# A Mamba block with a ternary feed-forward on one core: the last product a half-step earlier, with its high and low parts interleaved

## The chip, the core and the metric

One core of one Trainium2 chip runs the whole program. The core has a matrix engine (TensorE, PE in the profile), a vector engine (VectorE, DVE), an activation engine (ScalarE, ACT), GpSimd (POOL) and a queue engine that issues most transfers (SyncE, SP). Each runs its own list of instructions in order and is held only by semaphores. The metric is the device time of one execution in microseconds (us). The kernel before takes 1459.09 us, the median of three runs (1458.7 to 1459.52).

## The reference

Two blocks follow each other over x of shape (2, 2048, 256), all in float32:

```python
x = x + layernorm(mamba(layernorm(x)))
x = x + layernorm(ffn(layernorm(x)))

# mamba(x), d_inner 512, 16 states, conv 4, dt_rank 16
h = rmsnorm(x) * norm_w;  u, z = split(h @ in_proj.T)
uc = silu(conv_b + causal_conv4(u, conv_w))
dt, Bm, Cm = split(uc @ x_proj.T);  dt = softplus(dt @ dt_proj.T + dt_b)
# for each state n:  S[t] = exp(dt * A_n) * S[t-1] + dt * uc * Bm_n ;  y += C_n * S
out = ((y + uc * D) * silu(z)) @ out_proj.T + x

# ffn(x), hidden width 1024, w* and h* hold -1, 0 and 1
h = silu((x @ w1.T) * s1) * ((x @ w2.T) * s2)
h = gelu((h @ h1.T) * sh1);  h = gelu((h @ h2.T) * sh2)
out = (h @ w3.T) * s3
```

## The kernel before

**Chunks and rounds.** The 4096 tokens are cut into 16 chunks of 256. The program has 16 rounds, one for each chunk, written out by `iterate`, and a closing part of its own. In round c four things run beside each other, each for another chunk: the scan of chunk c, the head of chunk c+1 (norms, in_proj, convolution, dt), the tail of chunk c-1 (out_proj, norms, w1, w2, h1) and the end of chunk c-2 (h2, w3, the last norm). So the head is in rounds 0 to 14, the tail in rounds 1 to 15 and the end in rounds 2 to 15; rounds 2 to 14, thirteen of them, have all four.

**Half-steps.** A round has 32 half-steps `hs`, two for each of the 16 states. What stands in a half-step, on each engine, is written by hand in that engine's `body`, and sets the order of its instructions. The scan itself takes in each state n:

- POOL `front`: S = X times the row of B (L592), then the carried state is added (L595, step `dBu{n}`). The product for state n stands in half-step 2n-3. It writes one of three S buffers, so it waits until PE has turned state n-3.
- ACT `front` (L1310): exp into `dA[0]` in the even half-step and `dA[1]` in the odd one, for the state after the one that VectorE scans. There is one `dA` of each kind, so the exp for state n+1 waits until VectorE has scanned the same half of state n.
- DVE `back` (L1730): the scan of one half of S, at the start of every half-step.
- PE `turn` (L808): S is transposed into `sT[0]` or `sT[1]`. The turns of state n-1 stand at the start of half-steps 2n and 2n+1.
- DVE `gather` (L1744): acc += C times `sT`, right behind the scan.

**The head** has the convolution: ACT forms its base (`cbase`, L1390, four instructions in half-step 14), and DVE adds three taps (L1764, four instructions each) in half-steps 16, 17 and 18.

**The end.** float32 is kept by splitting each activation into a rounded high part `Ghi` and a remainder `Glo`, so each product with weights is two matmuls. In half-step 11 ACT applies gelu to the two halves of the h2 result (L1503), rounds them into `Ghi` (L1509, steps `hi2_0` and `hi2_1`), and loads another table (L1527). POOL forms `Glo` (L662, `lo2_0` in half-step 12, `lo2_1` in 13). PE's `last_product` in half-step 15 multiplies with `w_3`: for each 128 tokens eight matmuls with `Ghi` (L979), then eight with `Glo` (L983). ACT copies the result to `o` (L1530, half-step 16), POOL scales it (L686, half-step 16), DVE takes its statistics (half-step 18).

**The tail** has w1 and w2 (`branch` on PE, half-steps 16, 17, 18 and 20), read by ACT (L1471, half-steps 16 and 17); then ACT's `silus` in half-step 18, which loads the silu table (L1438), applies silu four times and loads the other table back (L1447).

Branches on `some_lo` are for weights that the rounded format does not hold. They are not taken here; the weight pieces that SyncE streams belong to them alone.

## Time and profile before

| | us |
|---|---|
| median of three runs | 1459.09 |
| the profiled execution's own time | 1458.7 |
| its span, first to last instruction | 1456.9 |
| DVE busy | 1308.3 (90%) |
| PE busy (matmul) | 1280.5 (88%) |
| ACT busy | 1197.1 (82%) |
| POOL busy | 1135.3 (78%) |
| mean granted TensorE clock | 0.946 of full speed |

A row of the timeline reads: start, duration, engine, line, operation, output<-input, how many instructions were merged, and in brackets how long the engine stood idle before it and who released it. Durations of neighbours overlap by about 0.1 us, so for a sequence the distance from start to start counts. The chain that ended last is followed back from the last instruction and shows at each time the piece of work that everything after it waited for.

### The profile page before, as it was taken

Reading aid. Unit: us, or ns where it says so; the run is one execution under the profiler, and the core shown is the slowest. Engines: PE = TensorE matmul, PEld = TensorE weight load, DVE = VectorE, ACT = ScalarE, POOL = GpSimd, SP = SyncE. Lnnn points to the kernel's source line nnn. Section 1 sums busy time; section 2 is a strip of 40 time slices with the busy share of each in tenths; the row PEclk is TensorE's granted clock in tenths of the full one; section 3 lists DMA queues with packets and bytes.
Section 4 is the critical chain, followed back from the end, with each engine's and each line's share of the span. In section 5 each row is a group of like instructions: output and inputs, shape, how many; then the busy total and the mean of one; then the engine's idle time right before and its main releaser. Section 6 shows DMA issues by size and latency. Waiting matters only on the chain.

```text
span 1456.9 us, 27022 instructions
## 1 busy us (share of the span) xinstructions
PE 1280.5 (88%) x9264; PEld 1171.0 (80%) x9264; DVE 1308.3 (90%) x1993; ACT 1197.1 (82%) x2605; POOL 1135.3 (78%) x1351
## 2 busy tenths in 40 slices
PE   6556789899998999899998989999899989898897
PEld 4244588798988989798897889888898979888797
DVE  6999998999999998999999899999999899998842
ACT  6555688989898888989888898989888898987753
POOL 4746778888888888888888888888898888788620
PEclk8576899999999989999999999999999999999999
DMA  7400111110111111110111111011111110010100
GB/s 276 156 17 30 43 26 38 39 39 24 46 31 42 35 39 38 38 35 27 45 32 46 38 39 39 24 43 34 39 39 39 38 38 31 24 47 24 31 4 17
DMA packets 39168, 63.21 MB, mean 43 GB/s; under 512 B 5248, under 2 KB 19456, under 8 KB 38928
## 3 DMA queue, kind: packets, MB, share of 16 engines
q10 hardware_dynamic: 18944, 33.83, 7.4%
q1 hardware_dynamic: 19984, 26.02, 5.6%
q8 instruction: 170, 2.79, 0.8%
q14 instruction: 70, 0.57, 0.1%
HBM read 55.38 MB, written 4.46 MB: 41 GB/s over the span
## 4 chain that ended last, share of the span: by engine, by line
PE 36%; DVE 22%; ACT 20%; POOL 10%; issue 9%; DMA 2%; SPq 0%; ACTq 0%; DVEq 0%; POOLq 0%
DVE S L1730 8%; PE fP L784 7%; PE fP L785 7%; DVE acc L1744 6%; PE sT L808 5%; POOL S L592 5%; POOL Glo L662 4%; ACT dA L1310 4%; PE fP L772 3%; PE hP L772 3%; ACT Rw L1471 2%; ACT Rw L1438 2%; ACT Ghi L1479 2%; PE hP L951 2%; PE fP L983 2%
## 5 line engine op out<-in xcount | busy, mean ns | idle before, releaser
L592 POOL TENSOR_TENSOR S<-X,Bs 128x1024 f32<-128x1024 f32 x255 | 609.6, 2391 | 131.0 <-PE sT L808 99.5
L1730 DVE TENSOR_TENSOR_SCAN S<-dA,S 128x512 f32<-128x512 f32 x512 | 620.1, 1211 | 45.7 <-POOL S L595 22.8
L1310 ACT ACTIVATE dA<-delta,A 128x255 f32<-128x255 f32 x1024 | 444.6, 469 | 172.5 <-DVE S L1730 171.8
L808 PE MATMUL sT<-ident,S 128*128 128x128 f32 x2048 | 323.7, 285 | 93.3 <-DVE acc L1744 88.6
L784 PE MATMUL fP<-Ghi,w_h 128*128 128x256 f32 x1512 | 380.5, 291 | 0.4 <-ACT Rw L1497 0.4
L785 PE MATMUL fP<-Glo,w_h 128*128 128x256 f32 x1512 | 363.7, 279 | 0.0
L1744 DVE SCALAR_TENSOR_TENSOR acc<-sT,CT,acc 128x512 f32<-128x512 f32 x480 | 347.0, 726 | 13.0 <-PE sT L808 13.0
L808 PEld LDWEIGHTS sT<-ident,S 128*128 128x128 f32 x2048 | 244.2, 146 | 136.0 <-DVE S L1730 83.4
L784 PEld LDWEIGHTS fP<-Ghi,w_h 128*128 128x128 f32 x1512 | 284.8, 188 | 6.8 <-ACT Rw L1497 5.1
L785 PEld LDWEIGHTS fP<-Glo,w_h 128*128 128x128 f32 x1512 | 284.9, 188 | 0.0
L662 POOL TENSOR_TENSOR Glo<-Rw,Ghi 128x1024 fp32r<-128x1024 f32 x86 | 203.9, 2370 | 28.2 <-ACT Ghi L1509 19.4
L784 PE MATMUL fP<-xf_hi,w 128*128 128x256 f32 x480 | 130.0, 305 | 3.5 <-DVE Rw L1821 1.9
L772 PE MATMUL hP<-e_sp,w_in 128*128 128x256 f32 x496 | 122.9, 393 | 4.4 <-DVE z L1754 3.3
L785 PE MATMUL fP<-xf_lo,w 128*128 128x256 f32 x480 | 124.5, 294 | 0.0
L772 PEld LDWEIGHTS hP<-e_sp,w_in 128*128 128x128 f32 x496 | 93.0, 197 | 16.3 <-DVE z L1754 3.6
L784 PEld LDWEIGHTS fP<-xf_hi,w 128*128 128x128 f32 x480 | 97.1, 202 | 7.4 <-DVE Rw L1821 5.7
L785 PEld LDWEIGHTS fP<-xf_lo,w 128*128 128x128 f32 x480 | 97.4, 203 | 0.0
L1497 ACT ACTIVATE Rw<-fP,col 128x256 f32<-128x256 f32 x202 | 92.6, 458 | 5.0 <-PE fP L785 3.9
L1764 DVE SCALAR_TENSOR_TENSOR hP<-u_ext,col,hP 128x256 f32<-128x256 f32 x180 | 74.1, 478 | 0.0
L595 POOL TENSOR_TENSOR S<-S,carried 128x4 f32<-128x4 f32 x255 | 57.6, 226 | 20.0
L1471 ACT ACTIVATE Rw<-fP,col 128x256 f32<-128x256 f32 x120 | 49.6, 472 | 12.6 <-PE fP L785 12.0
L1503 ACT ACTIVATE Rw<-Rw 128x1024 f32<-128x1024 f32 x56 | 59.3, 1059 | 0.3
(280 smaller groups left out, 2329.2 us busy)
## 6 DMA issues: line engine op xcount, KB each, us to landing
Bs<-b_rows ACTq DMA_DIRECT2D x128, 256.0 KB, 3.2
xh<-in_x SPq DMA_DIRECT2D x16, 256.0 KB, 2.9
xt<-in_x SPq DMA_DIRECT2D x16, 256.0 KB, 3.1
out<-x SPq DMA_DIRECT2D x15, 256.0 KB, 2.2
Rw<-in_w SPq DMA_DIRECT2D x4, 512.0 KB, 4.3
Rw<-in_h SPq DMA_DIRECT2D x4, 512.0 KB, 5.9
delta<-in_h SPq DMA_DIRECT2D x3, 512.0 KB, 3.8
X<-in_h SPq DMA_DIRECT2D x3, 512.0 KB, 7.1
```

What stands on the lines that cost most here:

```text
L592: pool.tensor_tensor(s[:, :, :], X[par][:, :, :], row[:, None, :].broadcast_to([P, DT, T]), ALU.mult).then_inc(scan_pool.sem, 1)
L662: return pool.tensor_tensor(Glo[:, rows, :], Rw[:, rows, :], Ghi[:, rows, :].bitcast(F32), ALU.subtract)
L772: mm = pe.matmul(dst, lhs(i), rhs(i), start=(i == 0), stop=(i == k - 1))
L784: pe.matmul(dst, w[:, i, cols_], hi[:, i, :], start=(j == 0), stop=False)
L785: mm = pe.matmul(dst, w[:, i, cols_], lo[:, i, :], start=False, stop=(j == last))
L808: mm = pe.transpose(sT[t][:, d * P:(d + 1) * P], S[slot(third, n)][:, d, t * P:(t + 1) * P], ident[:, :])
L1310: a = act.activation(dA[half][:, i, 1:], delta[par][:, d, 1:], ACT.Exp, scale=A[:, d * N + n:d * N + n + 1])
L1471: act.activation(Rw[:, m, :], ring(1 - fp, f"a{i}")[:, t, :], ACT.Copy, scale=c_("w1_s", m)).then_inc(tail_act.sem, 1)
L1497: act.activation(Rw[:, m, :], bank[:, 0, :], ACT.Copy, scale=scale).then_inc(steps.sem, 1)
L1730: a = dve.tensor_tensor_scan(pair, dA[half][:, :, :].rearrange("p d t -> p (d t)"), pair, 0.0, ALU.mult, ALU.add)
L1744: a = dve.scalar_tensor_tensor(y, sT[t][:, :], w, y, ALU.mult, ALU.add)
L1764: a = dve.scalar_tensor_tensor(u, u_ext[:, d, k:k + T], c_("conv_w", d * CONV + k), u, ALU.mult, ALU.add)
```

## The change

Six things move within a round, and one product is written in another order. No arithmetic is added or taken away.

1. ACT: `hi2_0` leaves half-step 11, where it stood between the two gelus, for half-step 12; `hi2_1` goes from 12 to 13.
2. POOL: in half-step 13 the remainder `lo2_1` stands ahead of the scan's product instead of behind it.
3. PE: `last_product` goes from half-step 15 to 14, so that the turn at the start of half-step 15 stands behind it. It waits for `lo2_0` at its start and `lo2_1` in the middle of its first half, and alternates `Ghi` and `Glo`.
4. PE: three of the four `branch` parts go one half-step earlier.
5. ACT: the copy of the result goes from half-step 16 to 15.
6. DVE: the three taps go to half-steps 15, 16, 17, and the statistics of the end to 17. The base on ACT stays in 14.

SyncE's pieces for `w_3` move too, inside the branch that is not taken.

```diff
@@ steps of ACT in the end @@
-                        + ["gelu2_0", f"h2_{HM - 1}", "hi2_0", "gelu2_1", "hi2_1", "w3", "norm"])
+                        + ["gelu2_0", f"h2_{HM - 1}", "gelu2_1", "hi2_0", "hi2_1", "w3", "norm"])
@@ POOL body @@
+                    if end and hs == 13:
+                        end_step(c - 2, par, hs)
                     if tail and hs in (5, 7):
                         tail_step(c - 1, 1 - par, hs)
                     if scan and hs % 2 == 1 and n + 2 < N:
                         front(c, par, third, n + 2)
...
-                    if end:
+                    if end and hs != 13:
                         end_step(c - 2, par, hs)
@@ PE last_product @@
+                pe.wait_ge(end_pool.sem, end_pool.at(g, "lo2_0"))
                 steps, chunk, name = last_reader(g + 2, "w3", tail=tail)
                 pe.wait_ge(steps.sem, steps.at(chunk, name))
...
+                for t in range(TT):
+                    dst = ring(gp, "w3")[:, t, :]
+                    tok = slice(t * P, (t + 1) * P)
+                    for k in range(HM):
+                        if t == 0 and k == (0 if stream else HM // 2):
+                            pe.wait_ge(end_pool.sem, end_pool.at(g, "lo2_1"))
+                        if not stream:
+                            pe.matmul(dst, Ghi[:, k, tok], w_3[:, k, :], start=(k == 0), stop=False)
+                            mm = pe.matmul(dst, Glo[:, k, tok], w_3[:, k, :], start=False, stop=(k == HM - 1))
...
-                for t in range(TT):
-                    for half in range(2):
-                        pe.wait_ge(end_act.sem, end_act.at(g, f"hi2_{half}"))
-                        for k in range(half * HM // 2, (half + 1) * HM // 2):
-                            pe.matmul(bank[:, t, :], Ghi[:, k, toks[t]], w_3[:, k, :], start=(k == 0), stop=False)
-                    for half in range(2):
-                        pe.wait_ge(end_pool.sem, end_pool.at(g, f"lo2_{half}"))
-                        for k in range(half * HM // 2, (half + 1) * HM // 2):
-                            mm = pe.matmul(bank[:, t, :], Glo[:, k, toks[t]], w_3[:, k, :],
-                                           start=False, stop=(k == HM - 1))
@@ PE tail_step and end_step @@
-                parts = {16: (0, (0, 1)), 17: (0, (2, 3)), 18: (1, B_ORDER[:2]), 20: (1, B_ORDER[2:])}
+                parts = {15: (0, (0, 1)), 16: (0, (2, 3)), 17: (1, B_ORDER[:2]), 20: (1, B_ORDER[2:])}
-                if hs == 15:
+                if hs == 14:
                     with pe.If(some_lo[0] != 0):
                         last_product(g, gp, True, tail)
@@ ACT end_step @@
-                if hs == 12:
-                    round_half(g, end_act, "gelu2_1", 1)
+                if hs in (12, 13):
+                    round_half(g, end_act, f"gelu2_{hs - 12}", hs - 12)
...
                 if hs == 11:
-                    round_half(g, end_act, "gelu2_0", 0)
                     gelu(g, end_act, f"h2_{HM - 1}", 1)
                     act.preload_act_table_set(LN_EXP)
-                if hs == 16:
+                if hs == 15:
                     act.wait_ge(end_pe.sem, end_pe.at(g, "w3"))
@@ DVE head_step and end_step @@
-                if hs in (16, 17, 18):
-                    k = hs - 16
+                if hs in (15, 16, 17):
+                    k = hs - 15
                     if k == 0:
                         dve.wait_ge(head_act.sem, head_act.at(h, "cbase"))
...
-                if hs == 18:
+                if hs == 17:
                     dve.wait_ge(end_pool.sem, end_pool.at(g, "out"))
                     stats(end_vec, g, ("stats", "aggr"), o, fstat, fmv)
```

**VectorE, half-steps 15 to 18 of a full round.** In the lists that follow `S<-dA,S` is the scan, `acc<-sT,CT,acc` the gather, `xf_lo` a step of the tail, `hP<-u_ext,col,hP x4` the taps, `stats<-o` and what follows it the statistics. Before:

```order
L1790 TENSOR_TENSOR xf_lo<-fP,xf_hi 128x512
L1730 SCALAR_TENSOR_TENSOR S<-dA,S 128x512
L1744 SCALAR_TENSOR_TENSOR acc<-sT,CT,acc 128x512
L1764 SCALAR_TENSOR_TENSOR hP<-u_ext,col,hP 128x256 x4
L1730 SCALAR_TENSOR_TENSOR S<-dA,S 128x512
L1744 SCALAR_TENSOR_TENSOR acc<-sT,CT,acc 128x512
L1764 SCALAR_TENSOR_TENSOR hP<-u_ext,col,hP 128x256 x4
L1730 SCALAR_TENSOR_TENSOR S<-dA,S 128x512
L1744 SCALAR_TENSOR_TENSOR acc<-sT,CT,acc 128x512
L1715 BN_STATS stats<-o 128x6 x2
L1719 MEMSET gate 128x1
L1721 BN_AGGR moments<-stats 128x2 x2
```

and with the change:

```order
L1783 TENSOR_TENSOR xf_lo<-fP,xf_hi 128x512
L1757 SCALAR_TENSOR_TENSOR hP<-u_ext,col,hP 128x256 x4
L1723 SCALAR_TENSOR_TENSOR S<-dA,S 128x512
L1737 SCALAR_TENSOR_TENSOR acc<-sT,CT,acc 128x512
L1757 SCALAR_TENSOR_TENSOR hP<-u_ext,col,hP 128x256 x4
L1723 SCALAR_TENSOR_TENSOR S<-dA,S 128x512
L1737 SCALAR_TENSOR_TENSOR acc<-sT,CT,acc 128x512
L1708 BN_STATS stats<-o 128x6 x2
L1712 MEMSET gate 128x1
L1714 BN_AGGR moments<-stats 128x2 x2
L1757 SCALAR_TENSOR_TENSOR hP<-u_ext,col,hP 128x256 x4
L1723 SCALAR_TENSOR_TENSOR S<-dA,S 128x512
```

The first taps now stand ahead of the scan and gather of half-step 16, and each scan from there to half-step 18 stands behind one more set of taps; the scan of half-step 18, the last row, stands behind the statistics too.

**ScalarE, half-steps 11 to 13.** `Rw<-Rw` is gelu, `Ghi<-Rw` the rounding, `dA<-delta,A` the exp for the scan. Before:

```order
L1503 ACTIVATE Rw<-Rw 128x1024
L1497 ACTIVATE Rw<-fP,col 128x256
L1509 CAST Ghi<-Rw 128x1024
L1503 ACTIVATE Rw<-Rw 128x1024
L1527 ACT_TABLE_LOAD
L1317 COPY carry<-S 128x4
L1310 ACTIVATE dA<-delta,A 128x255 x2
L1509 CAST Ghi<-Rw 128x1024
L1310 ACTIVATE dA<-delta,A 128x255 x2
```

and with the change:

```order
L1497 ACTIVATE Rw<-Rw 128x1024
L1491 ACTIVATE Rw<-fP,col 128x256
L1497 ACTIVATE Rw<-Rw 128x1024
L1520 ACT_TABLE_LOAD
L1311 COPY carry<-S 128x4
L1304 ACTIVATE dA<-delta,A 128x255 x2
L1503 CAST Ghi<-Rw 128x1024
L1304 ACTIVATE dA<-delta,A 128x255 x2
L1503 CAST Ghi<-Rw 128x1024
```

The first rounding has moved behind the table load and the exp of half-step 12.

**GpSimd, half-steps 9 to 15.** `S<-X,Bs` is the scan's product, `Glo<-Rw,Ghi` the remainder. Before:

```order
L592 TENSOR_TENSOR S<-X,Bs 128x1024
L595 TENSOR_TENSOR S<-S,carried 128x4
L592 TENSOR_TENSOR S<-X,Bs 128x1024
L595 TENSOR_TENSOR S<-S,carried 128x4
L662 TENSOR_TENSOR Glo<-Rw,Ghi 128x1024
L592 TENSOR_TENSOR S<-X,Bs 128x1024
L595 TENSOR_TENSOR S<-S,carried 128x4
L662 TENSOR_TENSOR Glo<-Rw,Ghi 128x1024
L592 TENSOR_TENSOR S<-X,Bs 128x1024
L595 TENSOR_TENSOR S<-S,carried 128x4
```

and with the change:

```order
L591 TENSOR_TENSOR S<-X,Bs 128x1024
L594 TENSOR_TENSOR S<-S,carried 128x4
L591 TENSOR_TENSOR S<-X,Bs 128x1024
L594 TENSOR_TENSOR S<-S,carried 128x4
L661 TENSOR_TENSOR Glo<-Rw,Ghi 128x1024 x2
L591 TENSOR_TENSOR S<-X,Bs 128x1024
L594 TENSOR_TENSOR S<-S,carried 128x4
L591 TENSOR_TENSOR S<-X,Bs 128x1024
L594 TENSOR_TENSOR S<-S,carried 128x4
```

Both remainders now stand ahead of the product for state 8, the third `S<-X,Bs` here.

## Rows read from the trace of the kernel before

**Rows 1.** Waits of DVE, rounds 2 to 14: engine line <- releaser, us, times, longest.
```profile
DVE S L1730 <- ACT dA L1310: 14.5, 41, 0.7
DVE X L1771 <- ACT hP L1419: 10.3, 13, 0.8
```

**Rows 2.** The chain that ended last: start us, us, engine, tile, line.
```profile
588.74 2.34 POOL Glo L662
...
600.09 1.28 ACT L1438
...
618.43 1.30 DVE X L1771 x2
...
683.25 1.28 ACT L1438
```

**Rows 3.** Timeline of ACT; the first row is of the round before.
```profile
515.56 1.28 ACT L1438 ACT_TABLE_LOAD   x1
...
581.59 1.04 ACT L1509 CAST Ghi<-Rw 128x1024 fp32r<-128x1024 f32 x1
...
585.00 0.87 ACT L1310 ACTIVATE dA<-delta,A 128x255 f32<-128x255 f32 x2
...
590.02 1.91 ACT L1390 ACTIVATE hP<-hP,col 128x256 f32<-128x256 f32 x4
...
593.72 0.59 ACT L1530 COPY o<-fP 128x512 f32<-128x512 f32 x1
...
599.18 0.89 ACT L1310 ACTIVATE dA<-delta,A 128x255 f32<-128x255 f32 x2
```

**Rows 4.** Timeline of DVE, same round, half-steps 14 to 21.
```profile
586.18 1.19 DVE L1730 TENSOR_TENSOR_SCAN S<-dA,S 128x512 f32<-128x512 f32 x1
...
589.71 0.68 DVE L1790 TENSOR_TENSOR xf_lo<-fP,xf_hi 128x512 fp32r<-128x512 f32 x1
590.30 1.21 DVE L1730 TENSOR_TENSOR_SCAN S<-dA,S 128x512 f32<-128x512 f32 x1
...
592.08 1.65 DVE L1764 SCALAR_TENSOR_TENSOR hP<-u_ext,col,hP 128x256 f32<-128x256 f32 x4
593.64 1.21 DVE L1730 TENSOR_TENSOR_SCAN S<-dA,S 128x512 f32<-128x512 f32 x1
...
596.98 1.22 DVE L1730 TENSOR_TENSOR_SCAN S<-dA,S 128x512 f32<-128x512 f32 x1
...
601.24 1.22 DVE L1730 TENSOR_TENSOR_SCAN S<-dA,S 128x512 f32<-128x512 f32 x1
...
607.52 1.22 DVE L1730 TENSOR_TENSOR_SCAN S<-dA,S 128x512 f32<-128x512 f32 x1 [0.31 <-ACT dA L1310]
```

**Rows 5.** Timeline of POOL, same round, half-steps 12 and 13.
```profile
583.77 2.37 POOL L662 TENSOR_TENSOR Glo<-Rw,Ghi 128x1024 fp32r<-128x1024 f32 x1
586.09 2.37 POOL L592 TENSOR_TENSOR S<-X,Bs 128x1024 f32<-128x1024 f32 x1
...
588.69 2.38 POOL L662 TENSOR_TENSOR Glo<-Rw,Ghi 128x1024 fp32r<-128x1024 f32 x1
```

**Rows 6.** Timeline of PE, same round: inside the last product, and the turn behind it.
```profile
591.12 0.74 PE L983 MATMUL fP<-w,Glo 128*128 128x256 f32 x4 [0.98 <-POOL Glo L662]
...
593.52 0.60 PE L808 MATMUL sT<-ident,S 128*128 128x128 f32 x4
```

**Rows 7.** Timeline of ACT, round 1: the base, and the exp of half-step 18.
```profile
173.25 1.91 ACT L1390 ACTIVATE hP<-hP,col 128x256 f32<-128x256 f32 x4
...
182.16 0.87 ACT L1310 ACTIVATE dA<-delta,A 128x255 f32<-128x255 f32 x2 [0.89 <-DVE S L1730]
```

**Rows 8.** Timeline of DVE, round 1: the scan of half-step 16.
```profile
174.24 1.21 DVE L1730 TENSOR_TENSOR_SCAN S<-dA,S 128x512 f32<-128x512 f32 x1
```

**Rows 9.** Timeline of DVE, round 15: the scan of half-step 14.
```profile
1334.25 1.22 DVE L1730 TENSOR_TENSOR_SCAN S<-dA,S 128x512 f32<-128x512 f32 x1 [2.67 <-ACT dA L1310]
```

**Rows 10.** Stretches: us, then PE PEld DVE ACT POOL busy (count), PE clock, DMA share, GB/s.
```profile
527.00:537.00 10.00, 9.47 (x47) 8.29 (x47) 9.14 (x13) 8.83 (x23) 9.34 (x7) 0.66 0.24 75
```

More of the change, by code:

```diff
@@ L459, in body @@
                                 sp.dma_start(piece, tiles_of(h2)[m, q]).then_inc(end_piece_in.sem, 16)
+                        for t in range(TT):
+                            with sp.Fori(0, HM) as k:
+                                sp.wait_ge(end_piece_used.sem,
+                                           end_piece_used.at(c - 2, 0) - 1 + LAYER_PIECES + t * HM + k)
+                                sp.dma_start(w_piece[:, :], w3.rearrange("(k p) n -> k p n", p=P)[k])\
+                                  .then_inc(end_piece_in.sem, 16)
                     with sp.Else():
@@ L466, in body @@
                     with sp.If(some_lo[0] != 0):
-                        if end:
-                            for t in range(TT):
-                                with sp.Fori(0, HM) as k:
-                                    sp.wait_ge(end_piece_used.sem,
-                                               end_piece_used.at(c - 2, 0) - 1 + LAYER_PIECES + t * HM + k)
-                                    sp.dma_start(w_piece[:, :], w3.rearrange("(k p) n -> k p n", p=P)[k])\
-                                      .then_inc(end_piece_in.sem, 16)
                         with sp.Fori(0, HM) as m:
@@ L707, in body @@
                         head_factors(h)
-                    if end:
+                    if end and hs != 13:
                         end_step(c - 2, par, hs)
@@ L955, in last_product @@
             def last_product(g, gp, stream, tail):
+                pe.wait_ge(end_pool.sem, end_pool.at(g, "lo2_0"))
                 steps, chunk, name = last_reader(g + 2, "w3", tail=tail)
                 pe.wait_ge(steps.sem, steps.at(chunk, name))
-                bank = ring(gp, "w3")
-                toks = [slice(t * P, (t + 1) * P) for t in range(TT)]
-                if stream:
-                    pe.wait_ge(end_pool.sem, end_pool.at(g, "lo2_1"))
-                    for t in range(TT):
-                        for k in range(HM):
-                            pe.wait_ge(end_piece_in.sem, end_piece_in.piece(g, LAYER_PIECES + t * HM + k))
-                            pe.matmul(bank[:, t, :], Ghi[:, k, toks[t]].bitcast(F32), w_piece[:, :],
-                                      start=(k == 0), stop=False)
-                            pe.matmul(bank[:, t, :], Glo[:, k, toks[t]].bitcast(F32), w_piece[:, :], start=False,
-                                      stop=(k == HM - 1)).then_inc(end_piece_used.sem, 1)
-                    pe.wait_ge(end_piece_used.sem, end_piece_used.at(g, END_PIECES - 1))
-                    pe.nop().then_inc(end_pe.sem, 1)
-                    return
@@ L975, in last_product @@
-                for t in range(TT):
-                    for half in range(2):
-                        pe.wait_ge(end_act.sem, end_act.at(g, f"hi2_{half}"))
-                        for k in range(half * HM // 2, (half + 1) * HM // 2):
-                            pe.matmul(bank[:, t, :], Ghi[:, k, toks[t]], w_3[:, k, :], start=(k == 0), stop=False)
-                    for half in range(2):
-                        pe.wait_ge(end_pool.sem, end_pool.at(g, f"lo2_{half}"))
-                        for k in range(half * HM // 2, (half + 1) * HM // 2):
-                            mm = pe.matmul(bank[:, t, :], Glo[:, k, toks[t]], w_3[:, k, :],
-                                           start=False, stop=(k == HM - 1))
+                for t in range(TT):
+                    dst = ring(gp, "w3")[:, t, :]
[6 more added lines that the diff above has]
+                            mm = pe.matmul(dst, Glo[:, k, tok], w_3[:, k, :], start=False, stop=(k == HM - 1))
+                        else:
+                            pe.wait_ge(end_piece_in.sem, end_piece_in.piece(g, LAYER_PIECES + t * HM + k))
+                            pe.matmul(dst, Ghi[:, k, tok].bitcast(F32), w_piece[:, :], start=(k == 0), stop=False)
+                            pe.matmul(dst, Glo[:, k, tok].bitcast(F32), w_piece[:, :], start=False,
+                                      stop=(k == HM - 1)).then_inc(end_piece_used.sem, 1)
@@ L985, in last_product @@
+                if stream:
+                    pe.wait_ge(end_piece_used.sem, end_piece_used.at(g, END_PIECES - 1))
+                    mm = pe.nop()
                 mm.then_inc(end_pe.sem, 1)
```

## The prediction

> **What bounds the kernel now.** I read the chain that ended last first. Once a round it runs from the products of h2 through PE to POOL's remainder `lo2_1`, through ACT's table load at 600.09 and the silus behind it, to DVE at 618.43, and on to the next round's table load at 683.25 [rows 2]. The table loads of neighbouring rounds are 83.16 us apart [rows 2], and thirteen rounds have this form. So no single engine is the bound; the end of h2, `silus`, then DVE take turns on the path, and what holds one of them back in its turn lengthens the round.
>
> Then DVE's waits: over rounds 2 to 14 it waits 14.5 us for the exps of ACT and 10.3 us for an ACT result at 618.43 [rows 1], 1.9 us a round. Both are waits for ACT, late because of `silus`. A delay of DVE alone could hide in them; a delay of ACT ahead of `silus` can't.
>
> Last the timelines of one full round, half-steps 11 to 21 [rows 3 to 6], to see how much room each moved instruction has. The other twelve rounds repeat it: in all of them the base of the convolution ends less than 0.2 us before DVE takes the first taps (591.93 against 592.08 in the rows).
>
> **The change, part by part.** Times are those of the round in the rows.
>
> *Rounding on ACT.* Taking `hi2_0` out from between the gelus brings the second gelu, the table load and the exp of half-step 12 forward by about 0.94 us (a cast of 1.04 less the overlap) [rows 3]. That exp then ends at 584.93 instead of 585.87. DVE starts the scan that needs it at 586.18 [rows 4], so it gains nothing. The two casts follow: `hi2_0` ends at about 585.9, `hi2_1` at about 587.6, and ACT is then where it was. Everything behind, the base above all, keeps its time.
>
> *POOL.* `lo2_0` started at 583.77, `lo2_1` at 588.69 [rows 5]. Now `lo2_0` can't start before 585.9. A remainder takes 2.32 us from start to start and a scan product with its carry 2.60 [rows 5], so `lo2_0` ends at 588.2, `lo2_1` at 590.55, and the product for state 8 at 593.15. It was ready at 588.7. DVE took it at 590.30 [rows 4]. Alone this would hold DVE for 2.85 us at the scan of half-step 16.
>
> *PE.* `lo2_1` was waited for 0.98 us, then 20 matmuls took from 591.12 to 593.52, 0.12 each [rows 6]. Now 24 matmuls follow `lo2_1`: 590.55 + 24 x 0.12 = 593.4. The product isn't earlier in time, only in the order. But the second turn of state 6 now stands behind it, and ends at 593.9. DVE's gather in half-step 16 needs it; POOL's product for state 9 too. ACT's copy of the result stood at 593.72 [rows 3] and stays there. The w1 products start at 593.9, as before.
>
> *Taps on DVE.* After `xf_lo` DVE is free at 590.30 and meets the first taps. They need the base, which ends on ACT at 590.02 + 1.91 = 591.93 [rows 3]. DVE stands still for 1.6 us, where before it scanned. Queued behind the waiting taps are the scans of half-steps 16 to 18, and ACT's exps wait for those. The taps take 1.56 (592.08 to 593.64) and end at 593.5. By then the product for state 8 (593.15) is there and the turn (593.9) comes before the gather asks for it (594.6). So the three delays lie beside each other and the taps' wait, the longest, counts: 1.6 us, not their sum.
>
> *The exp ahead of* `silus`. From 593.64 to 596.98 DVE does scan, gather, taps, 3.34 us; from 596.98 to 601.24 scan, gather, statistics, taps, 4.26 us [rows 4]. With the change both stretches come ahead of the scan of half-step 18: 593.5 + 3.34 + 4.26 = 601.1, and it ends at 602.3. Before, it started at 596.98 and ended at 598.2, and ACT's exp for the next state followed only at 599.18 [rows 3], with 1.0 us to spare. Now the exp waits until 602.3: ACT is 602.3 - 599.2 = 3.1 us late, right ahead of the table load on the chain. The earlier statistics don't help: they have to be passed before this scan.
>
> *Behind it.* DVE already waited 0.31 us for the first exp after `silus` at 607.52 [rows 4], so it is 3.1 us late there, though its own stall was 1.6. The chain goes on through ACT to 618.43 [rows 2], and all of the next round hangs on that. Nothing downstream has room that isn't itself a wait for ACT. So 3.07 us a round.
>
> *Sum.* Thirteen full rounds x 3.07 = 39.9. Round 1 has the taps and w1, w2 but no end: the base ends at 175.16 [rows 7], DVE would be free at 174.24 [rows 8], a stall of 0.95. The scan of half-step 18 ends at 175.2 + 1.56 + 2 x 3.34 + 1.2 = 184.6; ACT took its exp at 182.16, having waited for that scan [rows 7]; 2.4 late. Round 0 has the same taps and nothing behind them that ACT holds; I take its stall alone, by round 1's, 1.0. Round 15 has no taps. There DVE waits 2.67 us for the exp of half-step 14 [rows 9] and gets 0.94 back, then waits for the late product of state 8; bounds -0.94 and 2.85 - 0.94 = 1.9, and I take 0.8, since ACT's exp in half-step 18 of that round is late anyway. Together 39.9 + 2.4 + 1.0 + 0.8 = 44.1. The profiled execution took 1458.7 (span 1456.9), 0.4 below the median: 1458.7 + 44.1 + 0.4 = 1503.
>
> What isn't in the sum: alternating `Ghi` and `Glo` costs nothing if the spacing of 0.12 holds; if each of the 32 matmuls grew by 0.01, 0.3 us a round, 4 in all. SyncE's moved pieces are never issued.
>
> **The rivals.**
>
> *DVE's stall alone.* ACT makes up what it loses by the exp, through gaps that I don't see, and a round grows by 1.6 only: 1459 + 13 x 1.63 + 3 = 1483. For it: ACT is 82% busy. Against it: from 599.18 to 618.43 ACT is on the chain.
>
> *Absorbed.* DVE's stall disappears in its 1.9 us of waits a round [rows 1], if ACT isn't held at all: 1459 to 1461, no change. It needs ACT's exp in half-step 18 not to depend on a scan behind the taps; the order shows that it does.
>
> *The clock.* In the stretch 527 to 537 the granted clock was 0.66 of full speed, so it was at 1.2 GHz for most of it [rows 10], and that round took 600.09 - 515.56 = 84.53 us between its table loads instead of 83.16 [rows 2, 3]: 1.37 more. The change puts some 3 us more of idle time into PE each round, in short pieces between groups of matmuls. If each round then had such a stretch: 1503 + 13 x 1.37 = 1521, less what is paid already, about 1520. Against it: only one of the thirteen rounds was longer by this.
>
> The Trainium skill speaks for this one. "TensorE: Matmul & The Clock Gate", section "A second HAM failure mode: psum-queue depth-cycling", tells of a kernel in which frequent short idles of TensorE between groups made its clock swing between the two levels. By that rule the round of rows 10 would become the common case, the 1520 above; the trace so far agrees once in thirteen rounds.
>
> *Faster.* The 0.94 us that the table load and the exp gain ahead of half-step 12 count in every round, as they do in round 15, where DVE waits for that exp [rows 9]: 1459 - 13 x 0.94 = 1447. It decides from where DVE reaches the scan of half-step 14 before 585.87; in the full rounds it reaches it at 586.18, 0.3 too late. And it would need the base to end 1.6 us sooner than ACT's work allows.
>
> **How the numbers follow.** Forecast 1503: 0.62. DVE's stall alone, 1483: 0.13. Clock, 1520: 0.15. Absorbed or otherwise no change: 0.06. Faster, 1447: 0.04. The range takes in the second and third case, 1480 to 1521. The measurement can tell about 0.2% (3 us) from no change: slower 0.90, same 0.06, faster 0.04.
>
> **What would show it.** In the profile after: DVE idle about 1.6 us before the first taps, put down to ACT's base; DVE's wait for POOL at the scan of half-step 16 gone or small, since the taps hide it; ACT idle about 1.5 us before the exps of half-steps 17 and 18, put down to DVE's scan; the table loads of `silus` 86.2 us apart; the last product ending no earlier after the h2 products than now. The prediction is wrong if those table loads are less than 85 us apart, if the taps don't wait, or if the base comes sooner than 591.9 in a round counted like this one.

## The result, and the profile after

The changed kernel takes 1510.55 us (median of four runs, 1508.67 to 1510.95), the kernel before 1458.99 beside it (1458.7 to 1459.52): a ratio of 1.0351, 95% interval 1.0333 to 1.0368. It is slower by 51.6 us, where 1503 and so 44 us were forecast.

The page of the kernel after, its first lines and the clock by slices:

```profile
span 1507.6 us, 27022 instructions
PE 1310.3 (87%) x9264; PEld 1191.4 (79%) x9264; DVE 1308.9 (87%) x1993; ACT 1199.0 (80%) x2605; POOL 1135.0 (75%) x1351
...
PEclk8576799998999999899999999999999989998999
```

DVE, ACT and POOL do the same work in the same time, within 2 us of before, and their shares of the span are lower. So for these three engines the 50.7 us of longer span are waiting. Only PE's busy time grew, by 29.8 us, with the same count of matmuls: its mean granted clock went from 0.946 to 0.929.

**Where the time lies.** The table load ahead of `silus` stands once in each of rounds 1 to 15. The distances between them cut the difference up:

| | before | after | difference |
|---|---|---|---|
| start to the load of round 1 | 183.05 | 184.85 | +1.8 |
| into nine of the rounds 2 to 14, the normal ones | 82.9 to 83.3, one 84.53 | 86.2 to 86.5 | +3.3 each, +1.9 for that one |
| into the other four, the long ones | 83.2 | 87.65 to 87.80 | +4.5 each |
| rounds 2 to 14 together | 1082.6 | 1129.1 | +46.5 |
| into round 15 | 82.69 | 85.11 | +2.4 |
| from there to the end | 108.6 | 108.5 | -0.1 |

**A normal round.** The timelines of the kernel after, half-steps 12 to 21: start us, us, engine, line and what it is, and in brackets the idle time before it. First ACT:

```profile
769.12 1.28 ACT L1497 ACT_TABLE_LOAD   x1
...
776.90 1.03 ACT L1503 CAST Ghi<-Rw 128x1024 fp32r<-128x1024 f32 x1
...
780.31 1.91 ACT L1384 ACTIVATE hP<-hP,col 128x256 f32<-128x256 f32 x4
...
784.05 0.59 ACT L1523 COPY o<-fP 128x512 f32<-128x512 f32 x1 [1.04 <-PE fP L970]
...
785.07 0.87 ACT L1304 ACTIVATE dA<-delta,A 128x255 f32<-128x255 f32 x2 [0.34 <-DVE S L1723]
...
788.41 0.88 ACT L1304 ACTIVATE dA<-delta,A 128x255 f32<-128x255 f32 x2 [0.98 <-DVE S L1723]
...
792.67 0.87 ACT L1304 ACTIVATE dA<-delta,A 128x255 f32<-128x255 f32 x2 [1.81 <-DVE S L1723]
793.56 1.28 ACT L1432 ACT_TABLE_LOAD   x1
```

DVE:

```profile
782.25 1.66 DVE L1757 SCALAR_TENSOR_TENSOR hP<-u_ext,col,hP 128x256 f32<-128x256 f32 x4 [1.72 <-ACT hP L1384]
783.82 1.22 DVE L1723 TENSOR_TENSOR_SCAN S<-dA,S 128x512 f32<-128x512 f32 x1
...
787.16 1.22 DVE L1723 TENSOR_TENSOR_SCAN S<-dA,S 128x512 f32<-128x512 f32 x1
...
791.42 1.22 DVE L1723 TENSOR_TENSOR_SCAN S<-dA,S 128x512 f32<-128x512 f32 x1
...
801.00 1.22 DVE L1723 TENSOR_TENSOR_SCAN S<-dA,S 128x512 f32<-128x512 f32 x1 [0.83 <-ACT dA L1304]
```

POOL and PE:

```profile
776.26 4.69 POOL L661 TENSOR_TENSOR Glo<-Rw,Ghi 128x1024 fp32r<-128x1024 f32 x2 [2.29 <-ACT Ghi L1503]
780.92 2.39 POOL L591 TENSOR_TENSOR S<-X,Bs 128x1024 f32<-128x1024 f32 x1
783.39 0.20 POOL L594 TENSOR_TENSOR S<-S,carried 128x4 f32<-128x4 f32 x1
...
778.68 0.39 PE L969 MATMUL fP<-w,Ghi 128*128 128x256 f32 x1 [0.51 <-POOL Glo L661]
...
781.01 0.38 PE L969 MATMUL fP<-w,Ghi 128*128 128x256 f32 x1 [1.14 <-POOL Glo L661]
...
783.85 0.60 PE L809 MATMUL sT<-ident,S 128*128 128x128 f32 x4
```

Read it against [rows 3 to 6]. DVE stands still for 1.72 us ahead of the first taps, for the base that ends on ACT at 780.31 + 1.91. Up to the scan of half-step 18 it doesn't wait again: scan, gather, taps at a distance of 3.34, scan, gather, statistics, taps at 4.26, as forecast. The scan of half-step 16 at 783.82 has no wait for POOL, though its product was ready only at 783.59: the taps cover it, by 0.2 us. ACT waits for DVE three times, 0.34, 0.98 and 1.81 us, and longest ahead of the exp that stands before the table load of `silus`. From gelu's table load to the one of `silus` it is 793.56 - 769.12 = 24.44, against 600.09 - 578.98 = 21.11 before: +3.33, the whole growth of a normal round.

The 578.98 is gelu's table load in ACT's timeline of the kernel before:

```profile
578.98 1.28 ACT L1503 ACT_TABLE_LOAD   x1
```

The chain that ended last has moved. Before, it reached the table load of `silus` through POOL's `lo2_1` at 588.74 [rows 2], then PE's last product and ACT's copies of the w1 products:

```profile
591.12 0.74 PE fP L983 x4
...
596.04 0.84 ACT Rw L1471 x2
```

In the round of the kernel after it comes through the base, the taps and DVE's scans, and from the last of these through ACT's exp to the table load:

```profile
780.31 1.92 ACT hP L1384 x4
...
782.65 1.02 DVE hP L1757 x3
...
791.51 1.14 DVE S L1723
```

Of the waits by pair over rounds 2 to 14 (engine, line, releaser: us in total, times, longest), those that tell:

```profile
ACT dA L1304 <- DVE S L1723: 132.4, 164, 1.8
DVE hP L1757 <- ACT hP L1384: 22.3, 13, 1.7
DVE S L1723 <- ACT dA L1304: 19.8, 39, 0.8
DVE S L1723 <- POOL S L594: 18.4, 14, 1.4
```

The second row is new: 1.7 us in each of the thirteen rounds. The first was 93.5 before, in the same thirteen rounds; ACT passes the delay on. The wait of DVE for POOL, 18.3 before, hasn't grown.

**The long rounds.** Windows of the kernel after: us, busy time of PE, PEld, DVE, ACT, POOL with counts, granted clock, DMA share, GB/s. The first holds the last product of a long round, the second that of a normal one; the third lies in the fourth long round, and the last behind `silus` of a normal one:

```profile
689.00:699.00 10.00, 8.35 (x53) 7.74 (x52) 7.23 (x11) 7.32 (x17) 7.36 (x5) 0.83 0.10 30
776.00:786.00 10.00, 8.36 (x64) 7.67 (x63) 8.24 (x17) 8.58 (x21) 8.72 (x5) 1.00 0.08 28
...
892.00:902.00 10.00, 9.49 (x48) 8.45 (x48) 9.13 (x12) 8.51 (x23) 9.35 (x7) 0.66 0.27 80
...
793.00:803.00 10.00, 7.41 (x31) 6.34 (x32) 8.28 (x14) 9.94 (x16) 7.63 (x20) 0.66 0.01 2
```

The matmuls in the first of them, and DVE behind them:

```profile
693.37 0.58 PE L969 MATMUL fP<-w,Ghi 128*128 128x256 f32 x1 [1.15 <-POOL Glo L661]
...
693.96 0.41 PE L969 MATMUL fP<-w,Ghi 128*128 128x256 f32 x1
694.18 0.41 PE L970 MATMUL fP<-w,Glo 128*128 128x256 f32 x1
694.39 0.41 PE L969 MATMUL fP<-w,Ghi 128*128 128x256 f32 x1
...
697.81 0.60 PE L809 MATMUL sT<-ident,S 128*128 128x128 f32 x4
...
698.45 0.75 DVE L1737 SCALAR_TENSOR_TENSOR acc<-sT,CT,acc 128x512 f32<-128x512 f32 x1 [1.06 <-PE sT L809]
```

Normal or long, PE waits for the same times in the last product, 0.51 and 1.15. In the long one the first 16 of the 24 matmuls behind the second wait stand 0.21 apart instead of 0.12, half of full speed, 1.2 GHz. The second turn of state 6 ends 1.6 us later against the first row of the product, and the gather waits 1.06 for it. Three of thirteen rounds go this way. In the fourth the product runs at full speed, and the clock is low from 894.8 to 901.6, 14.7 us behind the table load of `silus` at 880.09: the same place, and the same 0.66, as in the one long round of before [rows 10]. Each of the four is 1.2 to 1.3 longer, 5 us together. The last window shows a low clock that costs nothing: it lies right behind `silus` (793.56), in a round of 86.53. Twelve of these thirteen rounds have such a stretch there; before, seven had one. So most of what the mean clock lost is lost where nobody waits for PE.

### The profile page after: what moved, and what is told of

It is laid out like the page before. It is cut to its first block, busy times and chain, and to the rows that moved or that the text cites. A ratio compares the mean times of both kernels' runs of the same rounds, so it can differ in the third digit from the quotient of the medians.

```text
span 1507.6 us, 27022 instructions
## 1 busy us (share of the span) xinstructions
PE 1310.3 (87%) x9264; PEld 1191.4 (79%) x9264; DVE 1308.9 (87%) x1993; ACT 1199.0 (80%) x2605; POOL 1135.0 (75%) x1351
## 4 chain that ended last, share of the span: by engine, by line
PE 30%; DVE 29%; ACT 27%; issue 9%; POOL 3%; DMA 1%; SPq 0%; ACTq 0%; DVEq 0%; POOLq 0%
DVE S L1723 10%; DVE acc L1737 7%; PE fP L785 6%; PE fP L786 6%; ACT dA L1304 5%; PE sT L809 4%; DVE hP L1757 4%; PE fP L773 3%; ACT Rw L1497 2%; PE hP L773 2%; PE hP L952 2%; ACT Rw L1432 2%; POOL Glo L661 2%; DVE fP L1792 2%; ACT hP L1384 2%
## 5 line engine op out<-in xcount | busy, mean ns | idle before, releaser
L785 PE MATMUL fP<-xf_hi,w 128*128 128x256 f32 x480 | 139.7, 322 | 28.5 <-DVE Rw L1814 15.3
L785 PEld LDWEIGHTS fP<-xf_hi,w 128*128 128x128 f32 x480 | 104.0, 217 | 38.4 <-DVE Rw L1814 19.2
L786 PE MATMUL fP<-xf_lo,w 128*128 128x256 f32 x480 | 133.7, 309 | 0.0
L786 PEld LDWEIGHTS fP<-xf_lo,w 128*128 128x128 f32 x480 | 105.0, 219 | 0.0
L1491 ACT ACTIVATE Rw<-fP,col 128x256 f32<-128x256 f32 x202 | 92.7, 459 | 5.0 <-PE fP L786 3.9
L969 PE MATMUL fP<-w,Ghi 128*128 128x256 f32 x224 | 61.8, 311 | 25.7 <-POOL Glo L661 25.7
L969 PEld LDWEIGHTS fP<-w,Ghi 128*128 128x128 f32 x224 | 46.8, 209 | 32.1 <-POOL Glo L661 32.1
```

Source lines behind the costliest of these rows:

```text
L785: pe.matmul(dst, w[:, i, cols_], hi[:, i, :], start=(j == 0), stop=False)
L786: mm = pe.matmul(dst, w[:, i, cols_], lo[:, i, :], start=False, stop=(j == last))
L969: pe.matmul(dst, Ghi[:, k, tok], w_3[:, k, :], start=(k == 0), stop=False)
L1491: act.activation(Rw[:, m, :], bank[:, 0, :], ACT.Copy, scale=scale).then_inc(steps.sem, 1)
```

## The experiments

Twelve kernels. Distances are between neighbouring table loads of `silus`, 83.2 before and 86.5 after in a normal round.

**1. The taps alone, on the kernel before.**

```diff
-                if hs in (16, 17, 18):
-                    k = hs - 16
+                if hs in (15, 16, 17):
+                    k = hs - 15
```

> The kernel before, with one edit: the three taps on DVE in half-steps 15, 16, 17 instead of 16, 17, 18; the statistics stay in 18. Theory (the taps wait for the base, the scan of half-step 18 comes late, and ACT's exp ahead of silus with it): 1.6 us of waiting, the scan of half-step 18 ends at 601.4 on the clock of the round read before, where ACT could take it at 599.2: 2.2 us a round, 13 rounds, and 3.4 for rounds 0 and 1: about 1491. Rival, the order on POOL and PE is what costs and the taps are beside it: 1459 to 1465. Rival, DVE's stall alone without ACT: 1459 + 13 x 1.6 + 2 = 1482.

Measured 1494.45 us (1494.32 to 1495.23), ratio 1.0247 [1.0230, 1.0264]. The distance is 85.1 to 85.6, twice 87.1, and 83.2 into round 15. The taps alone give 36 us where the whole change gives 51. Into a normal round they put 2.3 us, where 2.2 was forecast; the two long rounds, 1.6 longer each, were not. Both have a stretch of low clock 18 to 19 us behind the table load of `silus`.

**2. The taps and the statistics.** As 1, and on DVE

```diff
-                if hs == 18:
+                if hs == 17:
                     dve.wait_ge(end_pool.sem, end_pool.at(g, "out"))
```

> The kernel before with both edits on DVE: taps in 15, 16, 17 and the statistics of the end in 17. Theory: the statistics, 0.94 us, now stand ahead of the scan of half-step 18 too, so 3.1 us a round: about 1503, nearly all of the change. Rival, POOL and PE cost: 1459 to 1465, and the statistics change nothing against the kernel with the taps alone.

Measured 1501.78 (1500.24 to 1502.99), ratio 1.0292 [1.0275, 1.0310]. The distance is 86.1 to 86.6 in every full round, with no long one, and 0.85 more than with the taps alone. DVE's two moves, with nothing moved on ACT, PE and POOL, give 3.15 of the 3.3 us of a normal round. Two steps of the sum are thereby shown: the taps' wait, and that whatever stands ahead of the scan of half-step 18 lengthens the round.

**3. The reverse: DVE as before, in the changed kernel.** The two edits above undone.

> The changed kernel with DVE as before (taps 16, 17, 18, statistics 18); ACT, POOL and PE as changed. Theory of overlapping delays: POOL's product for state 8 is ready at 593.2 instead of 588.7, the scan of half-step 16 waits 2.9 us, and after ACT's 1.0 us of room 1.9 a round are left: with rounds 2 to 14 and 2.4 for round 15 about 1487; the rounds with a low clock in the last product may add up to 3. Rival, DVE's taps are the whole cause: 1459 to 1463.

Measured 1492.96 (1492.47 to 1494.25), ratio 1.0238 [1.0221, 1.0255]; distance 85.6 to 85.7, with two long rounds of 86.4 and 86.6. So without DVE's part 34 us stay, where 28 were forecast. In its place stands the wait that the taps had covered; of the waits of this kernel:

```profile
DVE S L1723 <- POOL S L594: 57.5, 27, 3.1
```

13 more of them than before, at 3.1 us at most, against 2.85 in the forecast for this delay alone. From gelu's table load to the one of `silus` the round is 2.2 longer, where 1.9 was forecast, and another 0.3 lies behind `silus`, in the next round's first part; I can't say by what. 34 from ACT, POOL and PE and 43 from DVE, but 51 together: they lie beside each other.

**4. POOL's order as before, in the changed kernel.**

```diff
-                    if end and hs == 13:
-                        end_step(c - 2, par, hs)
...
-                    if end and hs != 13:
+                    if end:
```

> The changed kernel with POOL's half-step 13 as before: the product for state 8 ahead of the remainder lo2_1. Theory: that product is ready at 590.8, but lo2_1 only at 593.2, so PE's last product ends at 596.0 and the turn behind it at 596.5; DVE's gather in half-step 16 waits for it from 594.9: 1.6 us a round more than in the changed kernel, 1510 + 21 = 1531. Rival, POOL's new order is what costs: faster than the changed kernel, towards 1470 to 1500.

Measured 1562.98 (1562.70 to 1563.27), ratio 1.0716 [1.0698, 1.0734]; distance 89.9 to 91.6. Dearer than either theory had it: see 6.

**5. POOL and DVE as before.**

> The changed kernel with both POOL's order and DVE as before; ACT's rounding and PE's last product in half-step 14 stay changed. Theory: the turn of state 6 behind the last product ends at 596.5, the gather of half-step 16 waits for it from 592.0, and the scan of half-step 18 ends 5.1 us later than before, 4.1 after ACT's room: 1459 + 13 x 4.1 + 2 = 1514. Rival, POOL's order and the taps together are the cause and PE's order is free: 1459 to 1470.

Measured 1550.78 (1549.94 to 1553.16), ratio 1.0622 [1.0605, 1.0640]; distance 89.3 to 90.9. DVE waits for the turn behind the last product, 95.5 us in 26 waits, up to 7.5. The product in half-step 14 stands ahead of a turn, and what it waits for, the turn waits for.

**6. ACT's later rounding alone, on the kernel before.**

```diff
...
-                if hs == 12:
-                    round_half(g, end_act, "gelu2_1", 1)
+                if hs in (12, 13):
+                    round_half(g, end_act, f"gelu2_{hs - 12}", hs - 12)
...
-                    round_half(g, end_act, "gelu2_0", 0)
```

> The kernel before with ACT's rounding moved alone (hi2_0 to half-step 12, hi2_1 to 13). Theory: lo2_0 starts at 585.9 instead of 583.8, POOL's chain shifts by 2.1 us, the last product ends at 595.6, and with it the w1 products and ACT's copies ahead of silus: 2.05 a round, about 1486. Rival, the 0.94 us by which the table load comes earlier counts: about 1447.

Measured 1515.95 (1513.48 to 1517.27), ratio 1.0380 [1.0363, 1.0398]; distance 86.9 to 88.5. The forecast was wrong by a factor of two, 27 us where 56 came, and the rival of a gain is refuted. One piece alone costs as much as the whole change; whether it costs more, the intervals leave open. PE, ACT and DVE in this kernel's timeline:

```profile
697.92 1.22 PE L983 MATMUL fP<-w,Glo 128*128 128x256 f32 x4 [3.25 <-POOL Glo L662]
698.94 1.91 PE L979 MATMUL fP<-w,Ghi 128*128 128x256 f32 x8
700.64 1.15 PE L983 MATMUL fP<-w,Glo 128*128 128x256 f32 x8
...
701.83 0.59 ACT L1529 COPY o<-fP 128x512 f32<-128x512 f32 x1 [3.60 <-PE fP L983]
...
702.26 0.75 DVE L1743 SCALAR_TENSOR_TENSOR acc<-sT,CT,acc 128x512 f32<-128x512 f32 x1 [2.10 <-PE sT L808]
```

POOL's `lo2_1`, behind a product that is itself later, comes 2.3 us later than before, counted from gelu's table load. What was left out is the clock. PE has waited 3.25 us, and the first twelve matmuls behind it take twice their time: the 20 take 3.7 us instead of 2.4. The clock is low there in every full round; in four of thirteen it falls a microsecond later, after some matmuls at full speed, and in one half a microsecond later. So in this round the product ends 2.3 + 1.3 = 3.6 us later and not some 2, and with it ACT's copy; the distance of this round is 3.7 longer, and it is one of the shortest. In the kernels of 4 and 5, PE waits 3.7 us in the middle of the product, 13 times each, and the next matmul runs at half speed in all thirteen rounds of 4 and in nine of 5. That goes with their missed 32 and 37 us; how much of those the clock carries, and how much the late turn, wasn't separated.

**7. The last product back in half-step 15, the rest as changed.**

> The changed kernel with PE's last product back in half-step 15, so behind the second turn of state 6; all else as changed. Four rounds of the changed kernel are 1.2 us longer than the others: the granted clock fell in their last product, and DVE's gather waited 1.06 us for the turn behind it. Theory: with the turn ahead of it the fall costs nothing there, and the other 3.3 us a round stay: 1510.5 - 5 = 1505 to 1506, and DVE's waits for the turn of half-step 16 are gone. Rival, PE's order is a cause of its own: 1495 or less. Rival, it plays no part: 1510.

Measured 1507.26 (1503.53 to 1507.47), ratio 1.0327 [1.0309, 1.0344], against 1505 to 1506 forecast. The profiled execution is the fastest of the four, at 1503.5: its distances are 86.1 to 86.6, with no long round, and PE waits once a round, 1.1 us, where the changed kernel waits 0.5 and then 1.15. The other three took 1507.2 to 1507.5, at a mean clock of 0.933 and 0.934 instead of 0.943, and left no trace. So that the turn ahead of the product saves the price of the clock isn't shown: the median is 3.3 us below that of the changed kernel, and the intervals overlap. What is shown is the normal round. From gelu's table load to the one of `silus` it takes 24.43 in both kernels, so that the product stands a half-step earlier neither costs nor gives anything there; as forecast, it isn't earlier in time.

**8. A try at a faster kernel: the first w1 pair in the wait for `lo2_1`, on the kernel before.**

```diff
                     for half in range(2):
+                        if between is not None and t == 0 and half == 1:
+                            between()
                         pe.wait_ge(end_pool.sem, end_pool.at(g, f"lo2_{half}"))
...
-                        last_product(g, gp, False, tail)
+                        last_product(g, gp, False, tail,
+                                     (lambda: branch(g + 1, 1 - gp, 0, 0, False)) if tail else None)
```

> The kernel before, with the first pair of w1 products (8 matmuls, 1.0 us) issued inside the last product, where PE waits 0.98 us for lo2_1. Theory of the chain (lo2_1, last product, w1, ACT, silus): ACT's first copies come 0.85 us earlier and nothing else binds until the table load of silus, since ACT's room at the scan of half-step 18 is 1.0: 13 x 0.85 = 11 less, 1448. Rival, DVE is the bound and silus has room: 1459. Rival, PE gets later by waiting for xf_lo (590.3): above 1459.

Measured 1458.26 (1456.38 to 1459.36), ratio 0.9991 [0.9981, 1.0000]: no difference that can be told. PE's wait is filled, but the distances stay at 83.0 to 83.5. The rows of ACT and PE show why. ACT has the first two w1 copies early, but then waits for the next two. PE can start their products only when ACT has copied the last product's result, and that product ends 0.3 us later than before, since the w1 pair stands inside it.

```profile
593.45 0.85 ACT L1475 ACTIVATE Rw<-fP,col 128x256 f32<-128x256 f32 x2
594.85 0.84 ACT L1475 ACTIVATE Rw<-fP,col 128x256 f32<-128x256 f32 x2 [0.55 <-PE fP L785]
...
593.61 0.39 PE L784 MATMUL fP<-xf_hi,w 128*128 128x256 f32 x1 [0.24 <-ACT o L1534]
```

**9 and 10. Is the base the cause? Three quarters of it left out,** in the changed kernel (9) and in the kernel before (10).

```diff
-                    for d in range(DT):
+                    for d in range(DT - 1, DT):
                         u = hP[(d // 2 + 1) % 2][:, d % 2, :]
```

> The changed kernel with one of the four base instructions of the convolution instead of four (three quarters of the base are left out, so the convolution's values differ). The base ends some 1.4 us sooner, before VectorE meets the first taps. Theory A (the delays lie beside each other, and the product of state 8, ready at 783.6 in the traced round, binds as soon as the taps' wait is gone): a round gets back only 0.2 to 0.4 us, 1505 (1502 to 1508). Theory B (the taps' wait for the base is the one cause): nearly all comes back, 1470. Compare with the same edit on the kernel before.

> Control for the run above: the kernel before with one of the four base instructions (three quarters of the base left out). ScalarE saves 1.4 us a round just ahead of two exps and the copy of the last product, which ends at 593.5 there. Theory: ScalarE then waits for the product instead, and what follows keeps its time: 1457 to 1459. Rival: all ScalarE work ahead of the silus is on the path, 13 x 1.4 less, 1441.

Measured 1506.65 (1504.68 to 1508.64), ratio 1.0317 [1.0300, 1.0334], and 1459.25 (1458.34 to 1460.30), ratio 0.9999 [0.9989, 1.0008]. The edit by itself is worth nothing: in kernel 10 ACT, ready earlier, waits 1.28 us for PE's last product. With the change it takes away most of the taps' wait but not the time. DVE of kernel 9:

```profile
690.71 1.66 DVE L1757 SCALAR_TENSOR_TENSOR hP<-u_ext,col,hP 128x256 f32<-128x256 f32 x4 [0.34 <-ACT hP L1384]
693.46 1.22 DVE L1723 TENSOR_TENSOR_SCAN S<-dA,S 128x512 f32<-128x512 f32 x1 [1.08 <-POOL S L594]
```

The 1.72 in front of the taps have become 0.34 in front and 1.08 behind: the product of state 8, late by ACT's rounding, binds at once. A normal round is 0.2 shorter (86.3). Five long rounds instead of four eat part of that; in all five the clock is low in the last product.

**11. ACT's roundings as before, in the changed kernel.** The edit of 6 undone.

> The changed kernel with ScalarE's roundings where they were (the first between the two gelus, the second in half-step 12). The remainders on POOL start some 2 us sooner, the product of state 8 is ready at about 591, the last product ends 2 us sooner; the taps still wait 1.5 for the base. Theory A (taps and statistics on VectorE alone hold the round, as when they were moved alone, 1502): 1500 (1496 to 1503), the table loads of silu 86.3 us apart. Theory B (ScalarE's shift by one rounding is what holds the silus): 1480 or less. Theory C (the rounding costs nothing beside the rest): 1508 to 1511.

Measured 1503.78 (1503.18 to 1505.25), ratio 1.0303 [1.0285, 1.0320]; distance 86.4, one 87.6. The taps still wait 1.57. With POOL and PE 2 us ahead, the round is as long as with DVE's moves alone (2).

**12. Only POOL's order and PE's part.** Roundings, taps and statistics as before: the edits of 3 and 11 together.

> Of the changed kernel only POOL's order and TensorE's part (the last product a half-step earlier, high and low alternating, the branches, the copy of the result): the roundings on ScalarE and the taps and statistics on VectorE stand where they did before. POOL forms both remainders by about 588.4 and the product of state 8 by 591.0, where VectorE takes it at 590.3; TensorE's last product ends 2 us sooner, at 591.4. Theory A (VectorE waits 0.7 us a round for the product, and this goes through): 1459 + 13 x 0.7 = 1468. Rival (the earlier product lets ScalarE copy 1.5 us sooner and the silus follow): 1459 - 13 x 1 = 1446, faster than before.

Measured 1473.68 (1470.69 to 1476.40), ratio 1.0089 [1.0072, 1.0106]; distance 83.7 to 84.3, five at 84.7 to 85.2. This part loses as well, if only 0.9%, and the rival of a gain is refuted. POOL and DVE of this kernel:

```profile
761.63 2.39 POOL L661 TENSOR_TENSOR Glo<-Rw,Ghi 128x1024 fp32r<-128x1024 f32 x1 [0.78 <-ACT Ghi L1503]
...
766.69 1.23 DVE L1724 TENSOR_TENSOR_SCAN S<-dA,S 128x512 f32<-128x512 f32 x1 [1.60 <-POOL S L594]
```

I had `lo2_1` follow `lo2_0` at once; but it waits 0.78 for the second rounding, and DVE then waits 1.60 for the product, not 0.7. Only 0.7 of it reaches `silus`, since ACT had room ahead of its exp, which I hadn't counted: the 0.7 forecast came out by luck. Another 0.3 a round lies behind `silus`. ACT's copy of the result isn't held any more, and this gives nothing back: ACT's exps wait for DVE's scans, 0.9 us each time. The five longer rounds go with the clock: each follows a stretch of low clock of 6.8 us behind `silus`, the other eight one of 3.4.

What the three parts cost a normal round, alone and together: DVE's moves 3.15, the late roundings 3.7 and more, POOL and PE 1.0, all together 3.3. POOL's and PE's part costs 1.0 alone, but behind the late roundings it saves 1.2 (2.45 in kernel 3, 3.7 in kernel 6). None beats the kernel before, and neither pair that was run does, roundings with POOL and PE (3) or DVE with POOL and PE (11); DVE's moves with the late roundings weren't run.

## Why the prediction was right, and where it was off

**Bound.** Right. No engine is the bound alone, and `silus` is the point to which a delay must get. Shown by 2 (DVE's order alone moves it), by 6 (so does a later last product) and by 10 (1.4 us less of ACT's own time ahead of it does not, since ACT then waits for the last product).

**Taps.** 1.6 us of wait forecast, 1.7 measured, thirteen times. Right in place and releaser.

**Exp ahead of** `silus`**.** 3.07 a round forecast, 3.33 measured. (The working gives 602.3 - 599.18 = 3.12; the sum took 3.07.) ACT's two longer waits are 0.98 and 1.81, where about 1.5 was forecast for each. From the base's start to the table load it is 793.56 - 780.31 = 13.25, against 600.09 - 590.02 = 10.07: 3.18. The 0.1 too few are that slip, the step from DVE's last scan to ACT's exp, 1.25 where I took 1.2, and the one from the base to the taps. The other 0.15 lie ahead of the base, which starts 11.19 behind gelu's table load instead of 11.04. I had it at the same time: ACT then waits briefly before the second gelu, which the rounding had filled. Over thirteen rounds these two make 3 us.

**POOL and three delays beside each other.** Right, and shown best by 9, 11 and 3: take away the base's wait and the product binds; take away the late product and the base binds. The product was ready 14.47 behind gelu's table load, where 14.17 was forecast.

**PE.** Right that the product isn't earlier: the turn behind it starts at 783.85, 14.7 behind gelu's table load, where it stood 14.5 behind before (593.52 - 578.98), and `lo2_1` is waited for 1.14 instead of 0.98. In half-step 15 the normal round is as long (7).

**Clock.** Given a chance of 0.15 as the case of every round, and nothing in the sum. It came at a price in four rounds of thirteen, 1.24 each; less the one of before, 3.6 us. By the rule of the Trainium skill that stood with this rival ("TensorE: Matmul & The Clock Gate", section "A second HAM failure mode: psum-queue depth-cycling") the common case would have been the low clock; the trace agrees in part. The low stretches come more often, right behind `silus` in twelve rounds of thirteen instead of seven, and behind a short wait inside the last product in three instead of none, but only four of them make a round longer. So this term was mis-sized: it isn't all or nothing, and belonged into the sum with a share of the rounds. And I had read the trace of before as if only one round had a low clock; seven of the thirteen have a stretch of it behind `silus`, at no cost, and so has round 1 (0.75 from 186 to 192).

**Round 15.** 0.8 forecast, 2.4 measured; this step failed. DVE and ACT of the kernel after:

```profile
1381.73 1.22 DVE L1723 TENSOR_TENSOR_SCAN S<-dA,S 128x512 f32<-128x512 f32 x1 [1.84 <-ACT dA L1304]
...
1390.01 1.22 DVE L1723 TENSOR_TENSOR_SCAN S<-dA,S 128x512 f32<-128x512 f32 x1 [3.56 <-POOL S L594]
...
1395.98 0.75 DVE L1708 BATCH_NORM_STATS2 stats<-o 128x6 f32<-128x256 f32 x2 [0.99 <-POOL o L685]
...
1391.54 0.59 ACT L1523 COPY o<-fP 128x512 f32<-128x512 f32 x1 [5.04 <-PE fP L970]
...
1398.16 0.87 ACT L1304 ACTIVATE dA<-delta,A 128x255 f32<-128x255 f32 x2 [1.10 <-DVE S L1723]
```

The forecast went by the late product of state 8 alone. That wait came out at 3.56, over its bound of 1.9: the wait for the exp shrank from 2.67 to 1.84, as forecast, but the product comes at a fixed time, and who is early for it only waits longer. Yet this wait isn't what makes the round longer. In kernel 3 it is 3.54, and `silus` loads its table only 0.9 later behind gelu's load than before (21.97 instead of 21.07). In kernel 11 it is 1.71, and the load is as late as with the whole change (23.49 and 23.51).

Two other things hold the load. First the last product, on which ACT's copies hang in this round: in the kernels before, 1, 2, 3, 10 and 12 the load stands 6.6 to 6.7 behind the start of the product's last matmul, whenever that comes. In the kernel after that start is 1.3 later (15.68 behind gelu's load instead of 14.39). Part of this can be scatter: in kernel 10, where nothing in this round differs from before, it is 15.02. Then the statistics. They stand ahead of the scan of half-step 18 in this round too and wait for POOL's `o`, 0.99, and ACT's exp, which had no wait here before, waits 1.10 for that scan; the load is 7.8 behind the product's last matmul. So 1.3 + 1.1 = 2.4. POOL scales `o` late, 3.1 behind ACT's copy, since its product for state 9 stands ahead and waits for the turn behind the last product. In kernels 2 and 7, where that turn stands ahead of the last product, `o` follows the copy by 0.7, and the load stands 6.7 and 6.4 behind the last matmul, with the statistics moved all the same. I had counted the statistics in the full rounds and left them out here, and taken ACT's exp as late anyway.

**Rounds 0 and 1.** Round 1: from the base's start to the table load 184.85 - 172.52 = 12.33, against 183.05 - 173.25 = 9.80: 2.5, forecast 2.4. For round 0 1.0 was forecast. The stall is there, the scan of half-step 16 starts at 93.12 instead of 91.08; but the first scan of round 1 starts at 132.36, no later than the 133.11 of before. So it is made up within round 0. How much the start differs by itself limits this: the kernel of 10, which has none of the change, has its table load of round 1 at 185.09, 2 us later than the kernel before.

**The sum.** Full rounds 46.5 instead of 39.9 (3.0 by the size of the normal round, 3.6 by the clock), round 15 2.4 instead of 0.8, the start 1.8 instead of 3.4: 50.7 instead of 44.1. In the full rounds sign, mechanism and releaser stand. The size was 15% short, and that it wasn't more is in part luck, since the 1.6 too few in round 15 and the 1.6 too many at the start cancel.

## What to carry to other kernels

A step that is put earlier in an engine's list without its input coming earlier is a stall for all that stands behind it. Follow that to the point where the next engine has to have it, and count everything that now stands ahead of it: here a stall of 1.7 us became 3.3, since the taps and the statistics, too, came ahead of the scan that ACT's exp waits for.

Delays that lie beside each other neither add nor subtract. Undo one and the next takes its place, so test a change by adding its parts to the kernel before as well as by taking them out. And a gain ahead of an event with a fixed time is gone; don't subtract it from the wait behind. A long wait in a list of waits may still hold nothing up, as DVE's 3.56 us in round 15: ask of each one whether the round ends with it.

Where a matrix engine waits between groups of matmuls, price the wait with the slower matmuls behind it, above all when something urgent stands in its queue behind them.

## What the runs showed of the hardware

The granted clock behind a wait inside one product, by length of the wait, in the thirteen full rounds of one execution of each kernel. Read from windows of 2.3 us from the wait's end on:

| PE waited | kernel | low clock in that product |
|---|---|---|
| 0.9 to 1.2 once | before | 0 of 13 |
| 1.1 once | 7, its fastest execution | 0 of 13 |
| 0.5, then 1.14 | 3 | 1 of 13 |
| 0.5, then 1.15 | after | 3 of 13 |
| 0.5, then 1.14 | 9 | 5 of 13 |
| 3.2 to 3.6 | 6 | 13 of 13, in five 0.5 to 1 us late |
| 0.5, then 3.7 | 4 | 13 of 13, at the first matmul |
| 0.5, then 3.7 | 5 | 13 of 13, in four up to 0.6 us late |

The same program with the same waits falls in one round and not in the next, so in the middle rows it is a matter of share, and one trace doesn't give it closely. A low stretch costs only where something waits behind it. In kernel 9 as in the one after, each round with a slow product costs 1.2 to 1.6, a stretch right behind `silus` nothing. That doesn't hold for every kernel: in 12 and 3 stretches of 6.8 us that begin 2.4 to 3.4 behind the table load of `silus` lengthen the round by 0.6 to 1.0, six of six, while in the kernel after six stretches as long, from 1.8 to 2.5 behind it on, leave it as it is within 0.1. The mean granted clock, 0.929 against 0.946, would not have told them apart.
